# Epsilon of four layer normalisations: from VectorE to GpSimd

**Profiler page.** The page is one execution under the profiler, slowest core; times in us unless marked ns, Lnnn a source line. Parts: engine busy times, 40 slices in busy tenths (PEclk is TensorE's granted clock), DMA queues, the critical chain, the costliest instruction groups (busy, mean ns, idle before and its releaser), DMA issues. The chain is left out here.

```text
span 3465.5 us, 117972 instructions
## 1 busy us (share of the span) xinstructions
PE 3027.3 (87%) x42770; PEld 2282.7 (66%) x42771; DVE 2422.3 (70%) x5813; ACT 2166.8 (63%) x3891; POOL 1763.0 (51%) x2405
## 2 busy tenths in 40 slices
PE   5999999999996869998688888888888888688887
PEld 4777777777766857776466666666666666466665
DVE  3777777777764546666577777777777777466666
ACT  3777777777762246665366666666666666566665
POOL 2666666666655712222355555555555555444454
PEclk9999999999995589999799999999999999899999
DMA  2111111111116632222000000000000000011111
GB/s 80 49 49 52 45 51 52 44 52 52 44 33 203 205 85 70 68 72 69 12 22 17 16 16 18 19 16 16 16 20 16 16 16 20 20 41 41 48 41 45
DMA packets 170906, 162.16 MB, mean 47 GB/s; under 512 B 57726, under 2 KB 153057, under 8 KB 170689
## 3 DMA queue, kind: packets, MB, share of 16 engines
q1 hardware_dynamic: 143198, 134.91, 13.3%
q0 software_dynamic: 14992, 25.98, 2.4%
q10 hardware_dynamic: 12627, 0.05, 0.2%
HBM read 101.78 MB, written 59.13 MB: 46 GB/s over the span
## 5 line engine op out<-in xcount | busy, mean ns | idle before, releaser
L675 DVE TENSOR_REDUCE a_nmax<-a_F 69x2 f16<-69x786 f32 (+3 forms) x1152 | 1104.6, 979 | 352.8 <-PE a_F L485 200.7
L583 ACT ACTIVATE a_p<-a_S 128x788 f32<-128x788 f32 (+2 forms) x1152 | 884.9, 821 | 243.9 <-PE a_S L441 236.2
L395 PE MATMUL a_F<-a_xs,sb_attn_hi 128*128 128x197 f16 x2313 | 419.7, 266 | 12.3 <-DVE a_nmax L675 5.4
L736 POOL TENSOR_TENSOR a_settle<-a_settle 1x1 f32<-1x1 f32 x577 | 106.5, 185 | 634.7 <-DVE a_otok L689 253.5
L456 PE MATMUL a_F<-a_p,a_v 128*32 128x197 f32 (+1 forms) x6144 | 361.1, 351 | 0.2 <-DVE a_xtok L642 0.2
L395 PE MATMUL a_F<-a_xs,sb_attn_lo 128*128 128x197 f16 x1542 | 354.1, 264 | 0.0
L485 PE MATMUL a_F<-a_kq 32*128 32x197 f16 (+1 forms) x1536 | 210.3, 269 | 92.9 <-DVE a_nmax L675 62.0
L395 PEld LDWEIGHTS a_F<-a_xs,sb_attn_hi 128*128 128x128 f16 x2313 | 234.0, 103 | 67.4 <-issue 30.3
L809 POOL TENSOR_SCALAR a_h<-a_r,a_mv,a_rstd 128x192 f32<-128x192 f32 (+1 forms) x256 | 256.4, 1002 | 0.1
L797 POOL TENSOR_TENSOR a_xres<-a_xtok,sb_bo 128x384 f32<-128x384 f32 x128 | 128.5, 1004 | 246.3 <-DVE a_r L696 246.3
L485 PEld LDWEIGHTS a_F<-a_kq 32*128 32x128 f16 (+1 forms) x1536 | 82.1, 99 | 254.2 <-DVE a_nmax L675 134.8
(11 more groups left out here) (245 smaller groups left out, 8735.3 us busy)
## 6 DMA issues: line engine op xcount, KB each, us to landing
a_patch<-xp SPq DMA_DIRECT2D x64, 591.0 KB, 3.8
x_xtok<-grouped SPq DMA_DIRECT2D x36, 384.0 KB
h<-a_h SPq DMA_DIRECT2D x128, 96.0 KB
grouped<-x_h SPq DMA_DIRECT2D x36, 288.0 KB, 2.3
rt_xtok<-h SPq DMA_DIRECT2D x33, 288.0 KB, 4.2
f_xtok<-h SPq DMA_DIRECT2D x33, 288.0 KB, 3.0
out<-f_h SPq DMA_DIRECT2D x33, 288.0 KB, 2.4
rt_raw<-w SPq DMA_DIRECT2D x18, 384.0 KB, 4.1
```

Source lines behind the costliest of these rows:

```text
L395: ins = nc.tensor.matmul(out, l, rr, start=n == 0, stop=n == len(pairs) - 1, skip_group_check=True)
L583: ins = nc.scalar.activation(probs[(k * U + idx) % SETS][kt][0:m, :, :], S[0:m, :, kt * NT:kt * NT + NT], ACT.Exp, scale=scale)
L675: ins = nc.vector.tensor_reduce(out=dst, in_=src, op=ALU.max, axis=AX.X, negate=True)
```

**Timings so far.**

| | before |
|---|---|
| median of 3 runs | 3470.93 us (3469.05 to 3471.44) |
| the profiled execution's own time | 3467.32 us |
| its span | 3465.5 us |
| PE busy | 3027.3 us, 87% of the span |
| DVE busy | 2422.3 us, 70% |
| ACT busy | 2166.8 us, 63% |
| POOL busy | 1763.0 us, 51% |
| mean granted clock of PE | 0.932 of full speed |

**Task.**

```python
def _layernorm(x, axis=-1, eps=1e-05):
    m = jnp.mean(x, axis=axis, keepdims=True)
    v = jnp.var(x, axis=axis, keepdims=True)
    return (x - m) / jnp.sqrt(v + eps)
...
h = _L0_tok_ref(x, ...)                       # patches @ W + b, class token, positions
h = _layernorm(h + _L0_attn_ref(h, ...))      # 12 heads of 16
h = _layernorm(h + _L0_ffn_ref(h, ...))       # the best of 4 experts, 192 -> 768 -> 192
h = _layernorm(h + _L1_attn_ref(h, ...))      # 12 heads, 196 further keys that all images share
h = _layernorm(h + _L1_ffn_ref(h, ...))       # 192 -> 768 -> 192, and a low-rank mixture
```

**Modification.** In all four normalisations VectorE no longer adds epsilon behind `bn_aggr`, and no longer waits for its own `bn_aggr`. GpSimd gets a constant tile `eps`, adds it to the variance, waits for that, and takes the power as before. The cut diff shows `attention`, which serves both layers, and one of the two feed-forward stages, which are changed alike.

```diff
@@ attention
-    ve = sb(n_("ve"), [P, 2], F32)
+    ve, eps = sb(n_("ve"), [P, 2], F32), sb(n_("eps"), [P, 2], F32)
...
                     nc.vector.memset(tick[:, :], 0.0)
                     for tt, (t0, m) in enumerate(qtiles):
-                        nc.vector.bn_aggr(mv[0:m, tt, :], st6[0:m, tt, :]).then_inc(st_ready, 1)
-                    dve.wait_ge(st_ready, 2 * (img + 1))
-                    ins = nc.vector.tensor_scalar(ve[:, :], mv[:, :, 1], EPS, None, ALU.add)
+                        ins = nc.vector.bn_aggr(mv[0:m, tt, :], st6[0:m, tt, :])
                 ins.then_inc(done[kind], 1)
...
                     pool.wait_ge(done["spread"], nth("spread", 0, img))
+                    pool.tensor_tensor(ve[:, :], mv[:, :, 1], eps[:, :], ALU.add).then_inc(var_ready, 1)
+                    pool.wait_ge(var_ready, img + 1)
                     pool.tensor_tensor(rstd[:, :], ve[:, :], mhalf[:, :], ALU.pow).then_inc(rstd_ready, 1)
@@ ffn, and expert_ffn alike
-    NS = 2 * CT + 1
+    NS = 2 * CT
...
-                nc.vector.memset(ve[:, :], 0.0)
+                nc.vector.memset(tick[:, :], 0.0)
                 for c in range(CT):
                     nc.vector.bn_aggr(mv[:, c, :], st6[:, c, :]).then_inc(st_ready, 1)
-                dve.wait_ge(st_ready, NS * t + 2 * CT)
-                nc.vector.tensor_scalar(ve[:, :], mv[:, :, 1], EPS, None, ALU.add).then_inc(st_ready, 1)
...
                     pool.wait_ge(st_ready, NS * t)
+                    pool.tensor_tensor(ve[:, :], mv[:, :, 1], eps[:, :], ALU.add).then_inc(var_ready, 1)
+                    pool.wait_ge(var_ready, t)
                     pool.tensor_tensor(rstd[:, :], ve[:, :], mhalf[:, :], ALU.pow).then_inc(rstd_ready, 1)
```

More of the change, by code:

```diff
@@ L298, in attention @@
     xhi_ready, ohi_ready = sem(n_("xhi_ready")), sem(n_("ohi_ready"))
-    rec_ready, st_ready, rstd_ready = sem(n_("rec_ready")), sem(n_("st_ready")), sem(n_("rstd_ready"))
+    rec_ready, var_ready, rstd_ready = sem(n_("rec_ready")), sem(n_("var_ready")), sem(n_("rstd_ready"))
     h_ready = sem(n_("h_ready"))
@@ L724, in _ @@
             pool.memset(mhalf[:, :], -0.5)
+            pool.memset(eps[:, :], EPS)
             for x in xtok:
@@ L838, in ffn @@
     mv = sb(n_("mv"), [P, CT, 2], F32)
-    ve = sb(n_("ve"), [P, CT], F32)
+    ve, eps = sb(n_("ve"), [P, CT], F32), sb(n_("eps"), [P, CT], F32)
+    tick = sb(n_("tick"), [1, 1], F32)
+    var_ready = sem(n_("var_ready"))
     rstd = sb(n_("rstd"), [P, CT], F32)
```

**Estimate beforehand.** The prediction took TensorE as the fullest engine in both attentions, so only changes to its waits count. The terms summed to -4 us, nearly all from layer 1: 3467 us, between 3455 and 3479 in 8 cases of 10.

**Outcome.** The kernel needs nearly the same time, 0.33% more.

| | before | after |
|---|---|---|
| median of 7 runs | 3469.05 us (3467.16 to 3471.44) | 3481.94 us (3478.5 to 3485.9) |
| ratio after to before, 95% interval | | 1.0033 (1.0023 to 1.0044) |
| the profiled execution's own time | 3467.32 us | 3483.66 us |
| its span | 3465.5 us | 3481.6 us |
| PE busy | 3027.3 us | 3024.6 us |

The kernel became slower by 12.9 us, 0.33%. VectorE did 43 us less and GpSimd 33 us more, while TensorE's work stayed.

What follows compares the result with a forecast made beforehand.

Steps and rivals of the forecast that it cites:

- the last feed-forward: Last feed-forward: GpSimd's added 0.2 us hides in its 6.7 us wait for the load each chunk; 0 to 2 us won.
- The experts, taken to be alike: Expert feed-forward stage: assumed to behave like the last feed-forward, the addition off the path; no separate size given.
- Layer 0's attention: Attention of layer 0: GpSimd gives 0.21 us an image and pays 0.22; nothing, within 3 us either way.
- the other side: Layer 0: GpSimd's added 0.22 us delays the patches' low half, TensorE stalls 14 us: 3485 us; slower by over 0.2%: 0.22.
- Layer 1's attention: Attention of layer 1: VectorE loses 0.2 us an image, mostly into waiting; 0 to 0.1 reaches TensorE, up to 6 us.

**Why the prediction was wrong.**

**What slowed the kernel.** In the last feed-forward GpSimd's residual sum (the chunk's input and a bias, 128x576) comes right behind the normalisation's power. The added operation and its semaphore round start the sum 0.27 us later in each of 33 chunks. VectorE's fifth subtraction of a chunk (step 4 of 0 to 5, for the low half of the hidden values), whose two inputs are both in SBUF, starts while that sum runs and ended 0.41 to 0.42 us after it in 31 of the 33 chunks before and in 32 after. It took 0.73 us before and 1.00 after, in most chunks; the low-rank part followed as much later, and TensorE's wait for it grew from 0.70 to 0.98 us a chunk. The period, from one chunk to the next, grew from 13.387 to 13.634 us, 0.247 x 33 = 8 us of the 12.9 measured. With this stage alone changed the kernel took 3480.67 us against 3471.05. With a spare GpSimd addition in this stage of the old kernel, and VectorE's work untouched, it took 3481.14. With the changed kernel's residual sum moved ahead of the normalisation it took 3472.16. The Trainium skill, page "SBUF — State Buffer", section "Who interferes with whom", says that a VectorE instruction with two SBUF inputs contends with a GpSimd instruction that reads SBUF, and that the one issued first makes the other wait. The trace agrees as to this pair. It differs where the page lets the pair of ports be held for the whole instruction: the same subtraction took 0.56 us, undelayed, inside GpSimd's power of 1.81 us, though the power reads SBUF and had started first.

**The step that failed: the last feed-forward.** The prediction said that the added 0.2 us is off the path, because GpSimd waits 6.7 us in every chunk for the load that comes next, and TensorE for the split behind that load. It put the stage at 0 to 2 us won; 8 were lost. Both rows stayed as they were, 6.7 us of waiting a chunk and 1.1 us of TensorE's. The slack was real, but it only answers whether a later GpSimd delays the load. Between the power and the load stood a residual sum of 1.41 us, and it now ran further into VectorE's subtraction. The trace of before had the sign of it: one of the six subtractions of a chunk took 0.73 us and the others 0.56, and it ended 0.41 us behind the residual sum. A second sign stood among the prediction's own rows. VectorE's addition of epsilon took 490 ns in layer 0 and 170 ns in layer 1; the 490 were a mean of 0.78 to 0.80 us in 27 of 52 images, where it began just behind a GpSimd product of 0.85 us and ended with it, and 0.19 to 0.20 in the other 25. The prediction took the mean as the price of the addition.

**The experts, taken to be alike.** The traces have them alike, also in what was missed, though here the two operations meet only in some of the chunks. Of the 36 residual sums 4 held a subtraction beyond 0.57 us before and 15 after, by 1.6 and 4.0 us in total; it was 17 in each of the two other runs with the changed experts, and 4, 6 and 7 in the three with the old ones. The stage took 414.5 us instead of 411.8; the three profiles with the old experts gave 409.6 to 411.8, the three with the changed ones 412.4 to 414.5. With the last feed-forward put back, the rest of the change cost 3475.68 against 3471.05 us, ratio 1.0009 (0.9999 to 1.002). So the traces show 2 to 3 us more in this stage, about as much as the subtractions were held longer; the times alone do not show it. That the one is the cause of the other was not tested by a run of its own.

**Layer 0's attention: right that it is worth nothing, for a wrong reason.** The prediction let GpSimd win back 0.21 us an image of waiting for VectorE. That mean came from a sum of 11.9 us that lay in the last two images of the stage (6.64 and 5.28 us); in the 52 steady ones there was no such wait. What GpSimd pays was priced too low as well, 0.22 us against 0.26 measured, because its semaphore round took 0.08 us and not 0.04. What GpSimd does behind the normalisation, the low half of the patches (what is left of them after rounding to f16), did come later, and TensorE's wait at the product that needs it, between 200 and 1000 us, rose from 6.7 us, then for VectorE, to 16.6, now for the low half. That is the very mechanism that the prediction named for the other side, at 14 us in 64 images and 3485 us in all. The kernel took 3481.94 us, but that this is near is luck: the stage took 956.4 us against 956.5. TensorE's busy time between 200 and 1000 us fell from 787.9 to 781.0 us while the wait rose, so the wait seems to have taken the place of time booked as busy. Which chain holds the period there stays open.

**Layer 1's attention: nothing won, and the wait that took it was another.** Up to 6 us were expected from VectorE's shorter work, and most of its 0.2 us an image was to end in VectorE's wait for TensorE ahead of the correction of the queries. That wait stayed, 45.6 us before and 46.2 after in 58 images. It was the maximum right behind the removed addition that had to wait for TensorE instead: such waits ahead of the maxima rose from 181.4 us in 237 to 203.0 us in 294. None of it reached TensorE's work: the stage took 1274.8 us against 1274.4.

**What stays open.** The two feed-forward stages give some 10 of 12.9 us, and the interval of the ratio reaches from 8 to 15 us. The first image of the second attention took 82.7 us before and 87.3 after, and TensorE's granted clock from 1720 to 1730 us was 1.00 of full speed before and 0.75 after. But with the old attention and only the last feed-forward different both were seen too, 82.8 us with a clock of 1.00 there and 87.4 us with 0.83, so no part of the loss is put down to it.

**What to carry to other kernels.**

Slack in front of an engine's next wait doesn't make an added operation free: list what the pushed operations run beside, on VectorE when GpSimd is pushed, and look in the trace of before for instructions of one form with two durations. A mean over a stage, of a wait or of a duration, is worth a look at its distribution before it is spent in every iteration. When an operation must move to GpSimd, its order there can pay for it: with the large SBUF-to-SBUF sum placed first, the stage became shorter than it was (444.6 us against 448.3), added operation and all. The whole kernel was not: it took 3472.16 us against 3471.05, which is the same within the interval (ratio 0.9993 to 1.0013).

**What the runs showed of the hardware.**

- A VectorE subtraction with two SBUF inputs (128x384, 0.56 us alone) that meets a GpSimd addition (128x576, 1.41 us) ended 0.41 to 0.42 us behind the end of that addition in every such pair of both feed-forward stages, whether it had started 0.2 or 1.3 us before that end. Its length is set by the other engine: 0.73 us in most chunks of the kernel before, 1.00 in the one after. Started less than 0.15 us before that end, it took its 0.56 us.
- Size doesn't protect: a VectorE operation of 9 elements a row, started 0.16 us behind the GpSimd addition, took 1.27 us instead of 0.17.
- Nor does a single tensor input: VectorE's addition of epsilon (128x2, a constant added to one SBUF tensor) took 0.78 to 0.80 us instead of 0.17 to 0.20 when it started 0.08 to 0.10 us behind a GpSimd product of 0.85 us (128x591, f16), and ended 0.03 us behind it. Started just ahead of that product, it was not held.
- GpSimd's power does not do this. The subtraction took 0.56 us inside a power of 1.81 us with 9 elements a row.
- In the experts the first small GpSimd operation behind 8 us of idle time was dearer: the addition of epsilon took 413 ns there and the power behind it 860 ns; before, the power came first and took 1130 ns. In the last feed-forward, with no idle time before it, the addition took 193 ns. Idle time alone is not the reason: in the attentions the smallest addition (`a_settle`) took 185 ns behind 6 to 16 us of idle time. What else it takes stays open.
